# A macaron block with 64 experts: the planning of row blocks is spread over the expert stage before, and the blocks have 7 rows in place of 8

## The chip, the cores and the metric

One core of one Trainium2 chip. The metric is the device time of one execution of the program, in microseconds (us). All data are float32.

## The reference

The input x is 4 sequences of 1024 tokens with 128 features (4096 tokens, 32 tiles of 128). Three residual steps follow each other: half a mixture of experts, a causal attention, and half the same mixture again.

```python
def ffn(x):                       # 64 experts, each 128 -> 128 -> 128
    logits = xf @ expert_sel.T
    sel_val, sel_idx = top_k(sigmoid(logits), 4)
    gates = zeros(N, 64).at[arange(N)[:, None], sel_idx].set(sel_val)
    h = einsum('nd,kde->nke', xf, keys)
    return einsum('nke,kev->nv', relu(h) * gates[:, :, None], values)
x = x + 0.5 * ffn(layernorm(x))
x = x + attention(layernorm(x))   # one head of 128, causal, 1024 keys
x = x + 0.5 * ffn(layernorm(x))
```

## The kernel before, in words

**Halves and rounds.** The 32 tiles are two halves of 16 (`HT`). Each half goes through each mixture of experts by itself, so there are four rounds r = 0 to 3: 0 and 1 before the attention, 2 and 3 after it. The text calls their expert stages the first, second, third and fourth. `LAST` is 3.

**Routing.** For each round VectorE takes the four largest logits per token and works out a slot for each chosen pair of token and expert. Slots are sorted by expert, each expert begins at a multiple of 128. GpSimd scatters the token rows to a DRAM buffer `sorted_in` (L434, one indirect DMA for each tile and choice, 64 per round).

**An expert stage** (`experts`, L561 on TensorE, L870 on ScalarE, L1301 on VectorE) has `NG` = 32 groups g of four slot tiles. SP loads a group (L346, 256 KB). TensorE turns it (`turn`, L574), multiplies by the keys of the owning expert (`first`, L587) and by its values (`second`, L598). ScalarE copies between them (L877, L883, L891). VectorE copies the keys into `wk` (`stage`, L1316), two groups ahead, and may run up to three groups ahead of `first`. SP stores the result to `sorted_out` (L353). In step g each engine works on `turn(g+2)`, `first(g+1)`, `second(g)`. Part of the steps is a loop; the last `UNROLLED[r]` steps are written out. At g = 29 of stages 1 and 3 SP waits for the last scatter of the next round, issues the first four loads of the next stage, and only then stores groups 30 and 31.

**Bringing results back.** For rounds 0 to 2, GpSimd gathers the four result rows of each token (L450, 64 indirect DMAs per round) into a ring `yg` of eight tiles, once the last store of the stage has landed, and VectorE adds them with their gates (`combine`, L1274, one tile at a time in the second and fourth stage; `combine_two`, L1283, two tiles interleaved elsewhere). The gathers of round 2 (`gather(2)`) run beside the fourth stage: 14 tiles, then the block gathers, then the last 2 tiles.

**Round 3 ends in another way, by blocks.** Within a tile the rows of one expert lie one after the other in `sorted_out`, so they are fetched in blocks of `ROWS` = 8 neighbouring rows: at most `NB` = (512 + 64 x 7)/8 = 120 blocks for a tile. One indirect DMA for each tile (L462, `gather_blocks`) brings 120 blocks of 4096 bytes into `yblk`, which has eight places. For each tile and each j below 8 VectorE builds a matrix `picks` (L1249 and L1327) that holds, for each block, the gate of the token to which the block's row j belongs. TensorE then adds up the eight products (`join`, L666, 16 instructions in the trace per tile), and VectorE adds the sum to the residual (L1263).

**Planning the blocks** (`plan_blocks`, TensorE L617, VectorE L1181) stands in the 16 written-out steps of the third stage, k = 0 to 15. k 0 to 3: the gates of round 2. k 4: counts of rows, and the dense gates, of which ScalarE has made exp(-logit) (L863); VectorE makes 2(1 + e) and its reciprocal (L1192, L1205). k 5 to 7: blocks of each expert and tile, their first block and row. k 8 to 15: a `chart` of 128 columns of keys and 128 of gates for each tile, two tiles in a step (TensorE L637, L638), and `holder`, which says to which expert each block belongs (VectorE L1219, L1224).

**Spreading** stands between the third and the fourth stage. TensorE multiplies `holder` with the blocks' starts (L645, 16 matmuls), VectorE makes `row_key` and the row numbers for the block gathers from that (`place_blocks`, L1240). Then TensorE multiplies `holder` with `chart`, two tiles at a time (L653, 16 matmuls of 256 columns), in the two halves of PSUM pair `bank67`, and ScalarE copies each pair to `spread_out` in SBUF (L975, 128x512). VectorE picks tiles 0 to 3 before the first step of the fourth stage, 4 to 7 one row at a time in its 32 steps, and 8 to 15 after it. The joins use eight places in PSUM; from tile 8 on a join waits for the addition of the tile eight before it.

**The order at the end.** On VectorE: picks of 8 to 12, then joins 0 and 1, picks of 13, joins 2 and 3, and so on; joins 8 to 15; at last the combining of tiles 14 and 15 of round 2, and SP stores the last part of the result (L385).

The functions that the diff touches, with their line numbers:

Of the kernel before, what the change touches and what calls it, by code (L numbers as in the profile page):

```python
# [20 lines left out]
def moe_attention_macaron_kernel(nc, x, Wq, bq, Wk, bk, Wv, bv, expert_sel, keys, values, out):  # L21
# [4 lines left out]
    P = 128  # L26
# [24 lines left out]
    ROWS = 8  # L51
    NB = (P * TOP + E * (ROWS - 1)) // ROWS
    BUILT = 4
    PLANNED = 2 * BUILT
    LAST = ROUTES - 1
    UNROLLED = [UN, UN, 4 * UN, UN]
# [9 lines left out]
    with ctx:  # L66
# [38 lines left out]
        block_keys = sb("block_keys", [P, ROWS])  # L105
        iota_j = sb("iota_j", [E, NG * SG])
# [68 lines left out]
        holder = work[0:E, 2 * S:4 * S].rearrange("p (t n) -> p t n", n=P)  # L175
        chart = work[0:E, 4 * S:8 * S].rearrange("p (t n) -> p t n", n=2 * P)
        spread_out = xln[:, :, :].rearrange("p n d -> p (n d)").rearrange("p (t n) -> p t n", n=2 * P)
        picks = [work[:, t * ROWS * P:(t + 1) * ROWS * P].rearrange("p (j n) -> p j n", n=P) for t in range(HT // 2)]
# [7 lines left out]
        bank67 = pb("bank67", [P, 2, 512])  # L186

# [73 lines left out]
        halves_ready = sem("halves_ready")  # L261
        dense_ready = sem("dense_ready")
# [10 lines left out]
        spread_ready = sem("spread_ready")  # L273
# [13 lines left out]
        def skewed(eng, r, step, begin, rest):  # L287
# [6 lines left out]
            if r == 0:  # L294
                for g in range(UN):
                    step(g, g, g)
            first_turn = 1 if r == 0 else 0
# [101 lines left out]
        def _(gp):  # L399
# [17 lines left out]
            nc.gpsimd.memset(eps_c[:, :], EPS).then_inc(const_ready, 1)  # L417
            nc.gpsimd.iota(iota_ki[:, :], pattern=[[1, TOP]], base=0, channel_multiplier=0).then_inc(const_ready, 1)
# [54 lines left out]
            gather(2, range(HT - LAG))  # L473
            gather_blocks()
            gather(2, range(HT - LAG, HT))
# [3 lines left out]
        def _(pe):  # L479
# [36 lines left out]
            def route(r):  # L516
# [6 lines left out]
                else:  # L523
                    if r == 0:
                        pe.wait_ge(const_ready, 12)
# [35 lines left out]
            def experts(r, begin=True, rest=True):  # L561
# [41 lines left out]
                def step(g, n, u):  # L603
# [13 lines left out]
            def plan_blocks(k):  # L617
                if k == 4:
# [4 lines left out]
                elif k == 6:  # L623
                    pe.wait_ge(blocks_ready, 1)
                    nc.tensor.matmul(bank67[0:E, 1, 0:HT], upto[:, :], blocks_b[:, :], start=True, stop=True).then_inc(ends_mm, 1)
                elif k >= 8:
                    c = k - 8
# [11 lines left out]
                    last.then_inc(chart_mm, 1)  # L639

            def spread_blocks():
                pe.wait_ge(holder_ready, 1)
                pe.wait_ge(chart_ready, HT // 2)
                for t in range(HT):
                    last = nc.tensor.matmul(bank67[:, 0, 2 * t:2 * t + 2], holder[:, t, :], block_from[:, t, :], start=True, stop=True)  # L645
                last.then_inc(place_mm, 1)
                for c in range(HT // 2):
                    if c == 1:
                        pe.wait_ge(places_ready, 1)
                    elif c >= 2:  # L650
                        pe.wait_ge(spread_ready, c - 1)
                    for a in range(2):
                        last = nc.tensor.matmul(bank67[:, (c + 1) % 2, a * 2 * P:(a + 1) * 2 * P], holder[:, 2 * c + a, :],  # L653
                                                chart[:, 2 * c + a, :], start=True, stop=True)
                    last.then_inc(spread_mm, 1)

            def join(t):
                acc = (bank01, bank23, bank45, bank67)[t // 2 % 4][:, t % 2, 0:D]
                pe.wait_ge(picks_ready, t + 1)
                if t == 0:  # L660
                    pe.wait_ge(spread_ready, HT // 2)
                if t >= HT // 2:
                    pe.wait_ge(joined, t - HT // 2 + 1)
# [864 lines left out]
```

## Time and profile before

| what | us |
|---|---|
| three runs | 713.8, 715.55, 720.73 |
| median | 715.55 |
| the profiled execution, its own time | 716.32 |
| its span | 714.3 |
| busy in it: TensorE, GpSimd, VectorE, ScalarE | 526.3, 462.6, 383.8, 335.9 |
| mean granted clock of TensorE | 0.919 |

The span goes from the first to the last instruction of the profiled execution; 2.0 us of its own time lie around it. In the rows PE is TensorE, PEld its weight loads, DVE is VectorE, ACT ScalarE, POOL GpSimd, SP the engine that issues plain DMAs. PEclk is the granted clock of TensorE, where 1.00 is 2.4 GHz and 0.5 is 1.2 GHz. In a list in order of time the first number is the start in us, the second the duration; equal neighbours are merged (x8 is eight of them); brackets hold the idle time of the engine before it and what ended it. "issue" is time in which nothing that the profile shows was waited for.

### The profile page before, as it was taken

The numbers are of one execution on the slowest core, as the hardware profiler recorded it, in microseconds if no ns is written. First come the engines' busy times: TensorE is split into PE (matmuls) and PEld (weight loads), VectorE is DVE, ScalarE is ACT, GpSimd is POOL, SyncE is SP. The second block draws the span as 40 slices with busy tenths as digits, with TensorE's granted clock in tenths as the row PEclk, the third lists the DMA queues.
The fourth block names the chain that finished last, engine by engine and source line by source line (L and its number), as shares of the span: only waits on it lengthen the run. The fifth ranks groups of instructions, "written<-read, shape, count | busy, mean of one in ns | idle before, by whom it ended". The sixth has DMA issues, their size and how long they took to land.

```text
span 714.3 us, 14708 instructions
## 1 busy us (share of the span) xinstructions
PE 526.3 (74%) x3849; PEld 471.1 (66%) x3850; DVE 383.8 (54%) x1767; ACT 335.9 (47%) x676; POOL 462.6 (65%) x486
## 2 busy tenths in 40 slices
PE   3416000999959997589855798539999999999296
PEld 3314000999959996357643476529998879999286
DVE  5787700333314556357689556716359347767542
ACT  6032000777737765555634555315765326777000
POOL 2077777777737777777661777726777557773653
PEclk9999999999979999599976999858999959999599
DMA  8999712899758985211110111135886327997697
GB/s 319 355 313 381 322 51 91 264 286 286 242 174 279 289 273 178 67 52 52 49 53 12 53 53 52 52 107 182 288 286 206 132 87 233 276 293 228 176 253 190
DMA packets 81660, 134.55 MB, mean 188 GB/s; under 512 B 12560, under 2 KB 37712, under 8 KB 79568
## 3 DMA queue, kind: packets, MB, share of 16 engines
q1 hardware_dynamic: 64896, 96.75, 41.7%
q0 software_dynamic: 16640, 37.25, 17.7%
q8 instruction: 19, 0.31, 0.2%
q14 instruction: 25, 0.20, 0.1%
q10 hardware_dynamic: 80, 0.03, 0.0%
HBM read 64.78 MB, written 69.21 MB: 188 GB/s over the span
## 4 chain that ended last, share of the span: by engine, by line
PE 36%; POOL 32%; issue 15%; DVE 8%; DMA 6%; ACT 3%; SPq 0%; POOLq 0%; DVEq 0%; ACTq 0%
POOL sorted_in L434 17%; POOL yg L450 14%; PE bank L587 8%; PE bank L598 8%; PE bank L574 4%; DMA vals_sb<-sorted_out,restart 3%; PE bank L666 3%; PE bank L718 2%; PE bank L653 2%; PE bank L741 2%; DMA sorted_out<-yout 1%; DVE res L1292 1%; PE bank L731 1%; ACT xln L810 1%; DVE stats L1015 1%
## 5 line engine op out<-in xcount | busy, mean ns | idle before, releaser
L434 POOL DMA_INDIRECT sorted_in<-xln,pos x256 | 251.5, 983 | 138.5 <-issue 77.1
L450 POOL DMA_INDIRECT yg<-sorted_out,pos x192 | 186.8, 973 | 79.0 <-issue 68.6
L1316 DVE COPY wk<-keys_sb 128x128 f32 x512 | 88.2, 247 | 150.2 <-PE bank L587 129.1
L587 PE MATMUL bank<-sxT,wk 128*128 128x128 f32 x1024 | 140.8, 282 | 3.8 <-ACT sxT L877 3.0
L574 PE MATMUL bank<-ident,xin 128*128 128x128 f32 x512 | 81.3, 286 | 75.7 <-DMA xin<-sorted_in 52.3
L598 PE MATMUL bank<-vals_sb,hT 128*128 x1024 | 136.2, 276 | 0.0
L587 PEld LDWEIGHTS bank<-sxT,wk 128*128 128x128 f32 x1024 | 128.7, 197 | 6.1 <-ACT sxT L877 4.4
L598 PEld LDWEIGHTS bank<-vals_sb,hT 128*128 128x128 f32 x1024 | 125.5, 193 | 0.2
L877 ACT COPY sxT<-bank 128x512 f32<-128x512 f32 x128 | 75.6, 591 | 99.7 <-PE bank L574 99.5
L574 PEld LDWEIGHTS bank<-ident,xin 128*128 128x128 f32 x512 | 63.8, 148 | 78.2 <-issue 78.1
L891 ACT COPY yout<-bank 128x512 f32<-128x512 f32 x128 | 75.0, 586 | 53.3 <-PE bank L598 31.2
L883 ACT ACTIVATE hT<-bank 128x512 f32<-128x512 f32 x128 | 76.8, 600 | 33.5 <-PE bank L587 33.1
L500 PE MATMUL bank<-ident,xln 128*128 128x128 f32 x96 | 21.6, 367 | 52.8 <-ACT xln L810 52.8
L1274 DVE SCALAR_TENSOR_TENSOR res<-yg,gate,res (+1 forms) x120 | 42.4, 354 | 27.1 <-DVE res L1274 13.1
L500 PEld LDWEIGHTS bank<-ident,xln 128*128 128x128 f32 x96 | 14.9, 189 | 56.4 <-ACT xln L810 44.9
L810 ACT ACTIVATE xln<-res,shift,rstd 128x128 f32<-128x128 f32 x92 | 37.9, 483 | 6.3 <-DVE shift L1019 6.3
L718 PE MATMUL bank<-work 128*128 128x512 f32 (+3 forms) x96 | 36.5, 491 | 3.4 <-DVE xin L1379 1.7
L741 PE MATMUL bank<-xin,work 128*128 128x128 f32 x288 | 37.2, 275 | 0.0
L462 POOL DMA_INDIRECT vals_sb<-sorted_out,restart x16 | 20.2, 1266 | 23.2 <-issue 16.7
L741 PEld LDWEIGHTS bank<-xin,work 128*128 128x128 f32 x288 | 34.5, 192 | 0.0
L954 ACT COPY work<-bank 128x128 f32<-128x128 f32 (+7 forms) x32 | 20.3, 636 | 29.4 <-PE bank L731 29.4
L1418 DVE TENSOR_REDUCE nmax<-bank 128x1 f32<-128x128 f32 (+7 forms) x32 | 24.1, 753 | 11.6 <-PE bank L721 11.5
(156 smaller groups left out, 639.2 us busy)
## 6 DMA issues: line engine op xcount, KB each, us to landing
xin<-sorted_in SPq DMA_DIRECT2D x128, 256.0 KB
sorted_out<-yout SPq DMA_DIRECT2D x128, 256.0 KB
sorted_in<-work SPq DMA_DIRECT2D x16, 1024.0 KB, 12.7
sorted_in<-xln,pos POOLq DMA_INDIRECT x256, 2.2
yg<-sorted_out,pos POOLq DMA_INDIRECT x192
res<-in_L_attn_x_dram SPq DMA_DIRECT2D x8, 256.0 KB, 5.8
out_dram<-res SPq DMA_DIRECT2D x8, 256.0 KB, 3.4
vals_sb<-sorted_out,restart POOLq DMA_INDIRECT x16, 12.4
```

The lines of the kernel that those rows point to most:

```text
L434: nc.gpsimd.indirect_dma_start(out=Xs[h], out_offset=bass.IndirectOffsetOnAxis(ap=pos[:, t, k:k + 1], axis=0), in_=xln[:, t, :], in_offset ...
L450: nc.gpsimd.indirect_dma_start(out=yg[:, m % YR, k, :], out_offset=None, in_=Ys[h], in_offset=bass.IndirectOffsetOnAxis(ap=pos[:, h * HT + ...
L574: last = nc.tensor.transpose(bank01[:, s, q * P:(q + 1) * P], xin[:, u, q, :], ident[:, :])
L587: last = nc.tensor.matmul(bank23[:, s, q * P:(q + 1) * P], wk[:, u, q, :], sxT[:, s, q * P:(q + 1) * P], start=True, stop=True)
L598: last = nc.tensor.matmul(bank45[:, s, q * D:(q + 1) * D], hT[:, s, q * P:(q + 1) * P], vals_sb[:, bass.ds(e, 1), :].rearrange("p o d -> p ...
L718: last = nc.tensor.matmul(score_bank[j % 2][:, c, 0:n], QT[:, row, i * P:(i + 1) * P], KT[:, row, c * 512:c * 512 + n], start=True, stop=n ...
L741: last = nc.tensor.matmul(bank23[:, j % 2, 0:D], PT[:, j % 2, n * P:(n + 1) * P], V[:, row, n, :], start=(n == 0), stop=(n == i))
L810: last = nc.scalar.activation(xln[:, tile0 + q, :], res[:, tile0 + q, :], ACT.Identity, bias=shift[:, c, q:q + 1], scale=rstd[:, c, q:q + 1])
L877: nc.scalar.copy(sxT[:, u % 2, :], bank01[:, u % 2, :]).then_inc(sxT_ready, 1)
L883: nc.scalar.activation(hT[:, (u + 1) % 2, :], bank23[:, (u + 1) % 2, :], ACT.Relu).then_inc(h_ready, 1)
L891: nc.scalar.copy(yout[:, u % 2, :, :].rearrange("p q d -> p (q d)"), bank45[:, u % 2, :]).then_inc(y_ready, 1)
L1316: last = nc.vector.tensor_copy(wk[:, s, q, :], keys_sb[:, bass.ds(e, 1), :].rearrange("p o d -> p (o d)"))
```

## The change

- `ROWS` 8 becomes 7, so `NB` is 128 and a block has 3584 bytes. The division by 7 is a multiplication by 9363 and a shift by 16.
- 20 steps of the third stage are written out, not 16; the first four steps of the fourth stage are written out on every engine. Planning begins at k = 0 with the counts, and the gates of round 2 take k 0 to 2. The charts are at k 4 to 11, the placing matmuls at k 13 and 14 (eight tiles each), `place_blocks` at k 17 of VectorE, and the first two spreading pairs at k 16 and 17. Tile 0 is picked at k 19.
- The dense gates: ScalarE makes exp(-ln(2 + 2e)) right after its exponential; VectorE's two operations go.
- Only the gate half of each spread tile is copied to SBUF (`gates_out`, two copies of 128x128 per pair, on ScalarE); the key half is read by VectorE in PSUM. The pairs of tiles 4 to 7 are spread in the first two steps of the fourth stage, those of 8 to 15 after it. The joins have four places and wait for the addition four tiles before.
- `picks` of tiles 4 to 7 lie in `xln`, `holder` in the buffer of the logits.
- `combine` goes: in the second and fourth stage two tiles are combined together at the last step of each turn of four, interleaved, after the gathers of both.
- GpSimd gathers 15 tiles of round 2 before the block gathers, and one after them.

```diff
-    ROWS = 8
+    ROWS = 7
     NB = (P * TOP + E * (ROWS - 1)) // ROWS
+    ROWS_SHIFT = 16
+    ROWS_FACTOR = -(-2 ** ROWS_SHIFT // ROWS)
-    UNROLLED = [UN, UN, 4 * UN, UN]
+    UNROLLED = [UN, UN, 5 * UN, UN]
...
+        def spread_place(t):
+            bank = bank67 if t < HT // 2 else (bank01, bank23)[t // 4 % 2]
+            return bank[:, t // 2 % 2, t % 2 * 2 * P:(t % 2 + 1) * 2 * P]
+        def join_place(t):
+            return (bank45, bank67)[t // 2 % 2][:, t % 2, 0:D]
...
-            gather(2, range(HT - LAG))
+            gather(2, range(HT - 1))
             gather_blocks()
-            gather(2, range(HT - LAG, HT))
+            gather(2, range(HT - 1, HT))
...
@@ on TensorE
+                    if r == LAST and g in (0, 1):
+                        pe.wait_ge(picks_ready, BUILT // 2 * (g + 1))
+                        spread_two(BUILT // 2 + g)
...
+                elif k in (13, 14):
+                    half = k - 13
+                    if half == 0:
+                        pe.wait_ge(holder_ready, 1)
+                    pe.wait_ge(chart_ready, HT // 2 - 1 + half)
+                    for t in range(half * HT // 2, (half + 1) * HT // 2):
+                        last = nc.tensor.matmul(bank67[:, half, 2 * (t % (HT // 2)):2 * (t % (HT // 2)) + 2], holder[:, t, :],
+                                                block_from[:, t, :], start=True, stop=True)
+                    last.then_inc(place_mm, 1)
+                elif k in (16, 17):
+                    pe.wait_ge(places_ready, 1)
+                    spread_two(k - 16)
+            def spread_two(c):
+                for t in (2 * c, 2 * c + 1):
+                    last = nc.tensor.matmul(spread_place(t), holder[:, t, :], chart[:, t, :], start=True, stop=True)
+                last.then_inc(spread_mm, 1)
             def join(t):
                 pe.wait_ge(picks_ready, t + 1)
-                if t >= HT // 2:
-                    pe.wait_ge(joined, t - HT // 2 + 1)
+                if t < 2:
+                    pe.wait_ge(y_ready, NG * ROUTES)
+                elif t == 2:
+                    pe.wait_ge(picks_ready, 2 * BUILT)
+                elif t >= 4:
+                    pe.wait_ge(joined, t - 3)
                 pe.wait_ge(block_in[t], 16)
...
-            spread_blocks()
             experts(3)
+            for c in range(BUILT, HT // 2):
+                spread_two(c)
@@ on ScalarE
                     nc.scalar.activation(dense[:, :, :], lg[:, h * HT:(h + 1) * HT, 0:E], ACT.Exp, scale=-1.0).then_inc(gate_exp, 1)
+                    act.wait_ge(gate_exp, ROUTES)
+                    nc.scalar.activation(dense[:, :, :], dense[:, :, :], ACT.Ln, bias=two_c[:, 0:1], scale=2.0).then_inc(dense_log, 1)
+                    act.wait_ge(dense_log, 1)
+                    nc.scalar.activation(dense[:, :, :], dense[:, :, :], ACT.Exp, scale=-1.0).then_inc(dense_ready, 1)
...
+            def gates_out(c):
+                act.wait_ge(spread_mm, c + 1)
+                for t in (2 * c, 2 * c + 1):
+                    last = nc.scalar.copy(block_gates[t], spread_place(t)[:, P:2 * P])
+                last.then_inc(block_gates_out, 1)
@@ on VectorE
-                    if h == 1 and u % 2 == 1 and (g is None or g >= 0):
-                        tile_after(g, n, u)
+                    if h == 1 and u % UN == UN - 1 and (g is None or g >= 0):
+                        pair_after(g)
...
-            place_blocks()
             experts(3, rest=False)
-            for t in range(BUILT):
+            for t in range(1, BUILT):
                 pick_tile(t)
...
-            for t in range(HT - LAG, HT):
-                combine(2 * HT + t, t, t % 2)
+            combine_pair(2 * HT + HT - LAG, HT - LAG)
```

## Rows read from the trace of the kernel before

**Rows 1.** The chain that ended last, in order of time: start, us, what
```profile
382.41 2.11 DVE res L1292 x8
...
568.75 4.95 PE bank L645 x32
573.70 13.86 PE bank L653 x32
587.56 1.90 PE bank L574 x8
...
660.59 2.29 DMA sorted_out<-yout
...
664.96 9.56 DMA vals_sb<-sorted_out,restart
674.65 6.46 PE bank L666 x32
681.39 14.15 DMA vals_sb<-sorted_out,restart
695.68 12.76 PE bank L666 x112
```

**Rows 2.** Busy time of each engine in stretches; columns in the first line
```profile
core 0: us, PE busy (x) PEld busy (x) DVE busy (x) ACT busy (x) POOL busy (x), PEclk, DMA share, GB/s
...
568.00:588.00 20.00, 19.25 (x67) 15.82 (x68) 6.85 (x29) 4.51 (x8) 8.76 (x9) 0.57 0.33 103
...
596.00:661.00 65.00, 64.99 (x584) 64.72 (x581) 44.90 (x191) 47.16 (x87) 41.56 (x44) 1.00 0.89 266
...
681.40:695.50 14.10, 13.13 (x110) 12.31 (x108) 7.88 (x31) 0.00 (x0) 7.75 (x8) 1.00 1.04 250
```

**Rows 3.** End of the third expert stage, instructions in order of time
```profile
537.06 6.54 DVE L1205 RECIPROCAL nT<-nT 128x1024 f32<-128x1024 f32 x1
...
544.19 1.13 PE L587 MATMUL bank<-sxT,wk 128*128 128x128 f32 x8 [1.61 <-ACT sxT L877]
...
565.84 1.06 PE L598 MATMUL bank<-vals_sb,hT 128*128 x8
...
566.94 0.59 ACT L891 COPY yout<-bank 128x512 f32<-128x512 f32 x1 [1.29 <-PE bank L598]
...
568.48 1.76 SPq L346 DMA_DIRECT2D xin<-sorted_in  x4
...
576.81 0.98 POOL L450 DMA_INDIRECT yg<-sorted_out,pos  x1 [9.63 <-issue]
```

**Rows 4.** ScalarE at the start of the third expert stage
```profile
478.63 1.05 ACT L863 ACTIVATE nT<-lg 128x1024 f32<-128x1024 f32 x1
...
484.41 0.59 ACT L877 COPY sxT<-bank 128x512 f32<-128x512 f32 x1 [4.73 <-PE bank L574]
```

**Rows 5.** Gathers L450 in the second, then in the fourth expert stage: ns, starts
```profile
L450 POOL DMA_INDIRECT yg<-sorted_out,pos x65: 941/947/1072, 210.5 to 291.3; - x65
...
L450 POOL DMA_INDIRECT yg<-sorted_out,pos x56: 941/947/2970, 576.8 to 649.7; - x56
```

**Rows 6.** End of the second expert stage, in order of time
```profile
279.92 2.10 PE L598 MATMUL bank<-vals_sb,hT 128*128 x16
...
282.61 1.51 DVE L1274 SCALAR_TENSOR_TENSOR res<-yg,gate,res 128x128 f32<-128x128 f32 x4 [1.98 <-DMA yg<-sorted_out,pos]
...
291.32 0.95 POOL L450 DMA_INDIRECT yg<-sorted_out,pos  x1 [0.52 <-issue]
```

**Rows 7.** The tail, in order of time
```profile
659.83 1.15 PE L598 MATMUL bank<-vals_sb,hT 128*128 x8
...
664.96 5.68 POOL L462 DMA_INDIRECT vals_sb<-sorted_out,restart  x1 [14.28 <-issue]
...
708.67 2.93 DVE L1274 SCALAR_TENSOR_TENSOR res<-yg,gate,res 128x128 f32<-128x128 f32 x8
```

**Rows 8.** VectorE picks L1249 in a row, after the fourth expert stage
```profile
659.19 10.59 DVE L1249 SCALAR_TENSOR_TENSOR keys_sb<-xln,left 120x128 f32<-120x128 f32 x40
```

More of the change, by code:

```diff
@@ L293, in skewed @@
                 return
[L294 to L297, printed above, removed]
+            first_turn = 1 if r in (0, LAST) else 0
+            for g in range(first_turn * UN):
+                step(g, r * NG + g, g)
             with eng.Fori(first_turn, (NG - UNROLLED[r]) // UN) as i:
@@ L639, in plan_blocks @@
                     last.then_inc(chart_mm, 1)
[L641 to L655, printed above, removed]
+                elif k in (13, 14):
[10 more added lines that the diff above has]
+                    spread_two(k - 16)
@@ L664, in join @@
                 pe.wait_ge(block_in[t], 16)
                 for j in range(ROWS):
-                    last = nc.tensor.matmul(acc, picks[t][0:NB, j, :], yblk[t % (HT // 2)][0:NB, j, :],
+                    last = nc.tensor.matmul(join_place(t), picks[t][0:NB, j, :], yblk[t % (HT // 2)][0:NB, j, :],
                                             start=(j == 0), stop=(j == ROWS - 1))
@@ L891, in step @@
                         nc.scalar.copy(yout[:, u % 2, :, :].rearrange("p q d -> p (q d)"), bank45[:, u % 2, :]).then_inc(y_ready, 1)
+                    if r == LAST - 1 and g is not None and g - (NG - UNROLLED[r]) in (16, 17):
+                        gates_out(g - (NG - UNROLLED[r]) - 16)
+                    if r == LAST and g in (0, 1):
+                        gates_out(BUILT // 2 + g)
                     if r == 1 and g == NG - 2:
@@ L987, in _ @@
             experts(2, begin=False)
-            spread_blocks()
             experts(3)
+            for c in range(BUILT, HT // 2):
+                gates_out(c)
         @block.vector
@@ L1283, in combine_two @@
-            def combine_two(m):
-                for u in (m, m + 1):
-                    dve.wait_ge(gathered[u % 2], 16 * TOP * (u // 2 + 1))
-                start = me.count
-                for k in range(TOP):
-                    for u in (m, m + 1):
-                        if k:
-                            dve.wait_ge(dve_self, start + 2 * k - 1 + u - m)
-                        ins = nc.vector.scalar_tensor_tensor(res[:, u, :], yg[:, u % YR, k, :], gate[:, u, k:k + 1],
-                                                             res[:, u, :], ALU.mult, ALU.add)
+                nc.vector.tensor_tensor(res[:, HT + t, :], join_place(t), res[:, HT + t, :], ALU.add).then_inc(joined, 1)
@@ new lines, in combine_pair @@
+            def combine_pair(m, tile, ring=None):
+                for u in range(2):
+                    if isinstance(m, int):
+                        dve.wait_ge(gathered[u], 16 * TOP * (m // 2 + 1))
+                    else:
+                        dve.wait_ge(gathered[u], m * (16 * TOP // 2) + 16 * TOP)
+                start = me.count if me.loop_part is None else me.loop_part + me.count
+                for k in range(TOP):
+                    for u in range(2):
+                        if k:
+                            dve.wait_ge(dve_self, start + (2 * k - 1 + u))
+                        at = tile + u
+                        row = (yg[:, (m + u) % YR, k, :] if ring is None else
+                               yg[:, bass.ds(ring + u, 1), k, :].rearrange("p o d -> p (o d)"))
+                        ins = nc.vector.scalar_tensor_tensor(
+                            tile_of(res, at), row, gate[:, bass.ds(at, 1), k:k + 1].rearrange("p o d -> p (o d)"),
+                            tile_of(res, at), ALU.mult, ALU.add)
```

143 lines of the change are left out of this document (63 added, 80 removed).

## The prediction, made before the changed kernel was run

> **What bounds the kernel now.** I read the chain that ended last first, then the busy time by stretches, and then the timeline around the two places that the change touches. There is not one bound. The first two thirds of the span (scatters, first two expert stages, attention) are touched in one detail only. What is left are three places.
>
> First, the hole between the third and the fourth expert stage. The chain shows the placing matmuls (L645) for 4.95 us and the spreading matmuls (L653) for 13.86 us, and the fourth stage's first transposes start only at 587.56 [rows 1]. In that stretch TensorE counts as busy, but at a granted clock of 0.57, that is mostly the lower level of 1.2 GHz, where the stage that follows has 1.00 [rows 2]. Yet the data for the fourth stage were asked for long before: SP issued its first four loads at 568.48 [rows 3], right after the last scatter. So this hole of nearly 20 us is the block spreading itself.
>
> Second, GpSimd's gathers beside the fourth stage. They start at 576.81, after the last stores of the third stage have landed [rows 3], 56 of them run until 649.7 [rows 5], and then GpSimd sits idle for 14.28 us until the last store of the fourth stage has landed and the first block gather starts at 664.96 [rows 7]. So before the change TensorE is late and GpSimd waits. The reader should keep that 14.28 us in mind: it is all that a faster TensorE can win before GpSimd is the later one.
>
> Third, the tail: from 664.96 to the end, 49.3 us. The first block lands after 9.56 us, two joins follow at low clock (6.46 us), then block gathers are waited for (14.15 us from issue to landing), then seven joins run back to back in 12.76 us, then eight combining steps and the last store [rows 1, 7].
>
> **The third expert stage, on TensorE.** Its last `second` starts at 565.84 and the last result copy ends at 566.94 + 0.59 = 567.53 [rows 3].
> - Added: the placing matmuls, the same 32 instructions, now in two steps: 4.95 us if they cost there what they cost now [rows 1]. I take 4.8.
> - Added: two of the eight spreading pairs, 8 of the 32 instructions of L653. 13.86/32 = 0.433 us each at a clock of 0.57 [rows 1, 2]; at a clock of 1.00 I estimate half, 0.22. That is 1.8 us here (3.5 if the clock stays low).
> - Moved ahead: the chart of the last step stood behind the last `second`; it is now before it. With its copy it fills the 1.85 us from 565.84 + 1.06 to the first placing matmul at 568.75 [rows 1, 3]; the matmuls are a little over half of that: +1.0 us.
> - Removed: VectorE's reciprocal of 6.54 us, which held back the staging of weights; TensorE then stood still 1.61 us, 1.9 us with what hung on it [rows 3].
> - ScalarE takes the reciprocal over as a logarithm and an exponential of the same 128x1024 tile: 2 x 1.05 us plus two waits on itself, about 2.3 us, right behind the 1.05 us exponential. The cover is the 4.73 us in which it then waits for the next transposes [rows 4]. Without that cover it would cost 2.3 us. Worth nothing here.
> - VectorE's plan starts four steps earlier, with the reciprocal and the 2x+2 gone and one multiplication more (about 0.2 us). Even parts 2 and 3 of the gates together are under the 2.2 us of one step. ScalarE's copies of the gate halves (two per pair, half the width of before) stand behind its result copy; the two pairs may hold the next sxT copy some tenths. I take nothing.
> Sum: +4.8 + 1.8 + 1.0 - 1.9 = +5.7 us, so the last `second` starts at 571.6 (bounds: 568, if the small matmuls hide; 576, if each new wait between the engines costs some tenths).
>
> **When the fourth stage's data come.** SP puts its store of the third last group ahead of the loads. That group's result would be ready at about 569.8, so the loads are issued at 570.0 and not at 568.48: +1.5 us. The gathers need the stores that follow; they started 8.33 us after the loads (576.81 - 568.48) [rows 3], which gives 578.3 (577 to 581). TensorE's first transposes can start at about 573.5, 14 us earlier than before. SP's queue holds nothing else.
>
> **What is late next: GpSimd.** TensorE took 73.4 us from 587.56 to its last result at 659.83 + 1.15 = 660.98 [rows 1, 7]. From 573.5 that would be 647. But now each pair of tiles is combined at the last step of a turn and waits for the gathers of both; behind that wait on VectorE stand the weight copies of the next steps, and TensorE waits for these. VectorE is two to three steps ahead, which absorbs about 6 us, not more. The second expert stage shows this state in this very trace: gathers from 210.5, TensorE's last matmuls end at 279.92 + 2.10 = 282.0, 71.5 us after the first gather [rows 5, 6]. The gathers' pace there is (291.3 - 210.5)/64 = 1.26 us; in the fourth stage (649.7 - 576.8)/55 = 1.325 us, for some single ones take up to 2.97 [rows 5]. The change puts one more tile (4 gathers) ahead of the block gathers, 60 in all: 60 x 1.26 to 60 x 1.325 = 75.6 to 79.5 us after 578.3, that is 653.9 to 657.8. By TensorE's side: 578.3 + 71.5 to 75.3 = 649.8 to 653.6, and 4.0 us from there to the first block gather as now (660.98 to 664.96): 653.8 to 657.6. Both sides agree. I take 656.0: **-9.0 us**. What else moved here is hidden by it: the picks of tiles 1 to 3 (21 x 0.265 = 5.6 us on VectorE [rows 8]) and two spreading pairs (1.8 us) at the start of the stage, and four pairs after its end (3.5 us at full clock, 7 at half), which have the 9.56 us until the first block lands. Of the 14 us that TensorE gains, 5 are lost to GpSimd's gathers.
>
> **The tail.** Each block is now 128 rows of 3584 bytes in place of 120 of 4096: 459 KB for 491 KB (-6.7%), and seven matmul pairs per join for eight (-12.5%).
> - From the first landing (674.65) to the tenth (681.39 + 14.15 = 695.54), 20.9 us, the DMA engines are full: share 1.04, 250 GB/s [rows 1, 2]. By bytes this shrinks by 1.4 us, by matmuls 2.6 us.
> - The seven joins back to back: 12.76 x 1/8 = -1.6 us [rows 1]. None of these joins waited for its data, and half of the late row gathers are gone, so the data should keep up; if they don't, this term is 0.
> - The last combining: 8 instructions with a wait each take 2.93 us [rows 7]; interleaved in pairs 8 take 2.11 [rows 1]: -0.7 us.
> - The order of picks: eight tiles (56 picks) stand between the last combining of the loop and the joins. 10.59/40 = 0.265 us each [rows 8], now one operand from PSUM; no row has this form, so bounds: 0.265 and 0.35 (the duration of one alone). Five tiles, 35 picks, must be ready before the first join is read, 9.3 to 12.3 us from about 657, that is 666 to 669; the first block lands at 656.0 + 9.56 = 665.6 and is joined by 668.5. Near, but nothing is late by more than a microsecond. Only four join slots remain for eight; VectorE reads a join in 0.29 us, so TensorE should not meet this. Worth nothing.
> - The 5.68 us of the first block gather [rows 7] I keep: nothing in the change explains it away.
> Sum: -2.0 - 1.6 - 0.7 = **-4.3 us** (-3 to -6).
>
> The Trainium skill, page "DMA: Bandwidth & Descriptors", section "Why a DMA increments its semaphore by 16 and not by 1", says that the engines used for one transfer follow from its count of rows: the largest number up to 16 that divides it. By that rule 120 rows sit on 15 engines with 8 rows each and 128 rows on 16 with 8 each, so that each engine's load would fall by 12.5% and not by 6.7%, and the first term above would be -2.6 where bytes alone give -1.4. No row here shows single engines.
>
> **The early detail.** In the second stage the last pair is combined after one wait (at 282.61) where one tile was; ScalarE's last copy, the last store and the first gather of the next round (291.32, only 0.52 us idle) hang behind it [rows 6]. Eight steps at 2.11 for four at 1.51: **+0.7 us** (0 to 1.5); the gathers behind run without a pause, so it should stay.
>
> **Sum.** -9.0 - 4.3 + 0.7 = -12.6 us. The profiled execution took 716.32 us for a span of 714.3; so 701.7 of span and 703.7 us. The median of the three runs, 715.55, is 0.8 us below the profiled one and all three lie between 713.8 and 720.7, so I leave it at 703.7.
>
> **Rivals.**
> A. The first block gather is quick, because GpSimd comes to it from the last row gather without a long pause, where it now takes 5.68 us after 14.28 us idle [rows 7]. For it: no other gather of the tail takes over 1 us. Against: the gather at 576.81, also after a long pause (9.63 us), took 0.98, so the pause is not the cause [rows 3]. 4.7 us less: 699.0. Chance 0.13.
> B. TensorE stalls more than in the second stage, because VectorE carries picks and double combining beside the wait, and the third stage ends late as well. Each turn late by 0.7 us gives 5 us: 708.7. For it: VectorE is at 44.90 of 65 us already [rows 2]. Chance 0.17.
> C. The work only moves: the new steps in the third stage each wait on another engine (plan, place, spread, copy, pick form one chain over three engines in six steps), so that the fourth stage starts at 583 or later. Then 4 us before the gathers' limit and the tail remain: 710 to 713, about 712. Against: VectorE is two to three steps ahead there. Chance 0.07.
> D. Slower than before. TensorE, now made to wait for gathers in every turn of the fourth stage, is granted the lower clock, as it was in the hole (0.57 [rows 2]). A step of 2.2 us would take 4.4, of which some 0.4 hide behind the gathers' pace of 2.5 to 2.65 per step: 1.8 us each. The gain of 12.6 us is used up at 7 such steps; with half of the 32 steps the time is 703.7 + 29 = 733. For it: TensorE's share in the stage falls from 1.00 to about 0.87. Against: in the second stage, paced by gathers in the same way, TensorE ended only 71.5 us after the first gather [rows 6], which slow steps would not allow. Chance 0.04.
>
> **Chances.** My forecast has 0.59, A 0.13, B 0.17, C 0.07, D 0.04. One per cent (7 us) is about what a measurement of this kernel can tell from no change. Faster by over 1% (below 708.4): all of the forecast and A, and about 0.8 of B, 0.86 together; within 1%: the rest of B and C, 0.10; slower: D, 0.04. The range: 697 takes in A and the small end of the tail, 710 takes in B and a start of gathers at 581.
>
> **What the next profile would show.** Right: no L645 or L653 block between the stages; fourth-stage transposes near 573.5; first gather of that stage near 578; VectorE's combining waits for gathers of several us in total; GpSimd without a long pause before the first block gather near 656; joins of about 1.6 us. Wrong: a third stage that ends after 576; a granted clock below 0.9 in the fourth stage; gathers that pause; picks well above 0.35 us; the first join reads later than 670 because of the picks.

## The result, and the profile after

The changed kernel takes 694.38 us (median of 4 runs, 692.70 to 696.68), the kernel before 717.02 us (median of 4 as well) on the same chip: ratio 0.9685, 95% interval 0.9622 to 0.9747. I had forecast 703.7 with a range of 697 to 710, so the time lies 2.6 us below the range, although the direction was right. The profiled execution has a span of 690.9 us; it was 714.3, so 23.4 us went where I had counted 12.6.

The changed kernel's timeline from the end of the third expert stage on (start, duration, instruction, idle time before it):

```profile
569.08 1.81 SPq L357 DMA_DIRECT2D xin<-sorted_in  x4
...
569.98 2.10 PE L610 MATMUL bank<-vals_sb,hT 128*128 x16
571.93 1.27 PE L586 MATMUL bank<-ident,xin 128*128 128x128 f32 x8
...
576.32 1.06 PE L610 MATMUL bank<-vals_sb,hT 128*128 x8
577.68 0.97 POOL L462 DMA_INDIRECT yg<-sorted_out,pos  x1 [11.08 <-issue]
...
652.13 1.01 POOL L462 DMA_INDIRECT yg<-sorted_out,pos  x1 [0.30 <-issue]
654.05 0.94 POOL L474 DMA_INDIRECT vals_sb<-sorted_out,restart  x1 [0.91 <-issue]
...
652.76 9.12 DVE L1282 SCALAR_TENSOR_TENSOR keys_sb<-bank,left,prod 128x128 f32<-128x128 f32 x35
```

The hole is gone: the fourth stage's transposes (L586) stand right behind the last `second` (L610), where 21.7 us lay between their starts before [rows 1, 3]. GpSimd no longer has the pause of 14.28 us before its first block gather, and that gather (L474) takes 0.94 us and not 5.68 [rows 7]. The end of the chain of waits (start, us, what):

```profile
654.05 4.47 DMA vals_sb<-sorted_out,restart
658.65 27.15 PE bank L683 x224
686.03 1.92 DVE res L1310 x7
```

All 16 joins (L683) run as one block without a wait for data, where before two DMA waits of 9.56 and 14.15 us stood in the chain beside 19.22 us of joins [rows 1]. The windows of the changed kernel:

```profile
core 0: us, PE busy (x) PEld busy (x) DVE busy (x) ACT busy (x) POOL busy (x), PEclk, DMA share, GB/s
568.00:588.00 20.00, 19.43 (x148) 17.28 (x149) 11.70 (x62) 12.90 (x27) 7.88 (x9) 1.00 0.76 232
596.00:649.00 53.00, 51.20 (x458) 50.77 (x457) 29.83 (x141) 37.32 (x69) 40.20 (x43) 1.00 0.88 263
658.70:673.00 14.30, 14.30 (x111) 14.30 (x112) 10.36 (x41) 0.00 (x0) 10.48 (x12) 0.86 0.98 352
```

The reader is to see 352 GB/s at a share of 0.98, where the kernel before moved 250 at 1.04 [rows 2]; and a clock of 1.00 where the hole was (0.57).

By pieces of the span: up to the first block gather 10.9 us are gained (664.96 to 654.05), and behind it 12.5 (49.3 to 36.85). I had 8.3 (the 9.0 less the 0.7 of the early detail) and 4.3. The experiments look for the causes of the two differences, 2.6 and 8.2 us.

### The profile page after: what moved, and what is told of

Its sections match the earlier page's. It is cut to its first block, busy times and chain, and to the rows that moved or that the text cites. A ratio compares the mean times of both kernels' runs of the same rounds, so it can differ in the third digit from the quotient of the medians.

```text
span 690.9 us, 14587 instructions
## 1 busy us (share of the span) xinstructions
PE 511.0 (74%) x3813; PEld 457.5 (66%) x3818; DVE 366.0 (53%) x1752; ACT 338.2 (49%) x686; POOL 454.9 (66%) x487
## 4 chain that ended last, share of the span: by engine, by line
PE 34%; POOL 29%; issue 15%; DVE 9%; DMA 8%; ACT 4%; SPq 1%; DVEq 0%; ACTq 0%; POOLq 0%
POOL sorted_in L446 18%; POOL yg L462 11%; PE bank L599 6%; PE bank L610 6%; DMA sorted_out<-yout 5%; PE bank L683 4%; PE bank L586 3%; PE bank L758 3%; PE bank L735 3%; DVE res L1310 2%; PE bank L748 2%; ACT xln L828 1%; PE bank L524 1%; DVE stats L1040 1%; PE bank L512 1%
## 5 line engine op out<-in xcount | busy, mean ns | idle before, releaser
L462 POOL DMA_INDIRECT yg<-sorted_out,pos x192 | 184.8, 962 | 81.8 <-issue 71.3
L1335 DVE COPY wk<-keys_sb 128x128 f32 x512 | 90.4, 259 | 165.4 <-PE bank L599 148.2
L610 PE MATMUL bank<-vals_sb,hT 128*128 x1024 | 136.2, 277 | 0.3 <-issue 0.3
L586 PE MATMUL bank<-ident,xin 128*128 128x128 f32 x512 | 81.2, 285 | 74.6 <-DMA xin<-sorted_in 51.8
L610 PEld LDWEIGHTS bank<-vals_sb,hT 128*128 128x128 f32 x1024 | 125.4, 193 | 0.8 <-issue 0.5
L586 PEld LDWEIGHTS bank<-ident,xin 128*128 128x128 f32 x512 | 63.0, 147 | 77.8 <-issue 76.8
L1310 DVE SCALAR_TENSOR_TENSOR res<-yg,gate,res (+1 forms) x192 | 53.2, 348 | 44.0 <-DMA yg<-sorted_out,pos 43.7
L969 ACT ACTIVATE work<-bank,nmax 128x128 f32<-128x128 f32 (+7 forms) x32 | 23.8, 744 | 11.3 <-DVE nmax L1437 11.2
## 6 DMA issues: line engine op xcount, KB each, us to landing
sorted_in<-work SPq DMA_DIRECT2D x16, 1024.0 KB, 12.4
```

The lines of the kernel that those rows point to most:

```text
L462: nc.gpsimd.indirect_dma_start(out=yg[:, m % YR, k, :], out_offset=None, in_=Ys[h], in_offset=bass.IndirectOffsetOnAxis(ap=pos[:, h * HT + ...
L586: last = nc.tensor.transpose(bank01[:, s, q * P:(q + 1) * P], xin[:, u, q, :], ident[:, :])
L610: last = nc.tensor.matmul(bank45[:, s, q * D:(q + 1) * D], hT[:, s, q * P:(q + 1) * P], vals_sb[:, bass.ds(e, 1), :].rearrange("p o d -> p ...
L1310: ins = nc.vector.scalar_tensor_tensor(tile_of(res, at), row, gate[:, bass.ds(at, 1), k:k + 1].rearrange("p o d -> p (o d)"), tile_of(res, ...
L1335: last = nc.vector.tensor_copy(wk[:, s, q, :], keys_sb[:, bass.ds(e, 1), :].rearrange("p o d -> p (o d)"))
```

## The experiments

Each change is made to the kernel before or to the changed kernel, as said. Each ratio, with its 95% interval in brackets, is against the kernel before, timed beside the run (medians of 716.99, 717.06 and 718.04 us). "..." marks lines left out. Starts and durations are those of one profiled execution of each kernel.

**1 and 2. The rows per block gather, in the kernel before:** 128 in place of 120, and 112 in the second.

```diff
-    NB = (P * TOP + E * (ROWS - 1)) // ROWS
+    NB = 128
```

> The kernel before with one number changed: NB 128 in place of 120, so each block gather asks for 128 rows of 4096 bytes (the eight extra blocks belong to no token, their picks are zero). Theory R (the count of rows decides: 120 rows are moved badly, 128 well): although 6.7% more bytes move, the first block gather takes about 1 us on GpSimd and not 5.7, a gather lands in about 6 to 7 us and not 12.4, the joins run back to back at 1.79 us, and the span falls by 7 to 9 us, to about 706. Theory S (the size of a row decides, 3584 bytes against 4096): the tail stays as it is or gets 1 to 2 us longer, span 714 to 716.

> The kernel before with NB 112: 112 rows of 4096 bytes, as many bytes as the changed kernel moves; blocks above 112 of a tile are left out of the result. Theory R in the form that a multiple of 16 rows is what counts: as fast as 128 rows or slightly faster, landing 6 us or less, span about 705 to 706. R in the form that only a full 128 rows are moved well: landing near 12 us, span 712 to 714. Theory S (bytes alone): the 20.9 us from the first to the tenth landing shrink by 6.7%, span about 712.

Measured: 714.51 (0.995, 0.9922 to 0.9979) and 714.70 (0.9958, 0.9929 to 0.9987). By the medians both more rows and fewer rows are 2.3 to 2.5 us faster than the 716.99 beside them, and not the 7 to 9 us that I had expected of 128. The gathers themselves (ns min/median/max; issue to landing, us), first with 128 rows, then with 112:

```profile
L462 POOL DMA_INDIRECT vals_sb<-sorted_out,restart x16: 935/939/6488, 667.6 to 695.1; - x16
...
DMA to landing us min/median/max: 5.2/6.2/9.8
```

```profile
L462 POOL DMA_INDIRECT vals_sb<-sorted_out,restart x16: 912/915/6070, 664.2 to 691.1; - x16
...
DMA to landing us min/median/max: 5.3/8.4/9.5
```

With 120 rows the median landing is 12.4 us after the issue. While gathers are queued, the windows show (one line each of 120 rows, 128 rows, 112 rows):

```profile
674.70:690.00 15.30, 15.12 (x108) 14.80 (x109) 6.91 (x27) 0.00 (x0) 9.70 (x10) 0.82 1.03 253
```

```profile
677.50:690.00 12.50, 12.49 (x87) 12.50 (x88) 5.20 (x20) 0.00 (x0) 8.10 (x10) 0.77 0.99 378
```

```profile
673.80:690.00 16.20, 16.20 (x123) 16.20 (x124) 8.08 (x31) 0.00 (x0) 10.00 (x12) 0.84 1.02 284
```

So a gather of 120 rows of 4096 bytes moves at 253 GB/s where one of 128 rows moves at 378, both at a share near 1. The transfers were the bound. A join took 12.76/7 = 1.82 us where seven ran back to back [rows 1], so joins without a wait use 491,520/1.82 = 270 GB/s of 120-row blocks; 253 is less than that, while 112 rows need 252 and have 284, and 128 need 288 and have 378. Without the bound of the transfers the joins are the bound, 31.60 and 31.36 us in one block, which is why only 2.5 us come out of a landing twice as quick. The first gather stays slow in both (6.49 and 6.07 us), which is the other part of what I had expected and did not get. Why 120 rows move so slowly, and 112 in between, no run here shows.

**3, 4 and 5. The parts of the change by themselves**, from the changed kernel. The first has 8 rows and 120 blocks, the second 128 blocks:

```diff
-    ROWS = 7
-    NB = (P * TOP + E * (ROWS - 1)) // ROWS
+    ROWS = 8
+    NB = 120
...
+                        pick_rows(BUILT + g % UN, 7)
```

> The changed kernel with blocks of 8 rows and 120 blocks, so only the spreading of the plan and what goes with it is left. Both theories: landing 12 us again, first block gather near 5.7 us if that belongs to the 120 rows and near 1 us if it belonged to the long pause of GpSimd before it. By my prediction's terms the start of the block gathers stays at about 654; the span is 701 to 704, or 4 to 5 us less if the pause was the cause.

> The changed kernel with blocks of 8 rows and 128 rows in each gather. Theory R: only TensorE's eighth matmul pair per join comes back, 16 x 0.22 = 3.6 us, plus 4 picks: span 694 to 696. Theory S: like the run with 8 rows and 120 blocks, 701 to 704.

The third keeps 7 rows, with `NB = 120`; it leaves the blocks above 120 of a tile out:

> The changed kernel with 120 rows of 3584 bytes in each gather (blocks above 120 of a tile are left out of the result). Theory R (rows that are a multiple of 16 are moved well, others badly, whatever their size): landing near 10 to 12 us, joins wait for data, 2 to 3 us longer than the changed kernel, 696.5 to 697.5. Theory S: as the changed kernel, landing 6 us.

| kernel | median us | ratio (95%) |
|---|---|---|
| spreading alone, 8 rows, 120 blocks | 701.57 | 0.9767 (0.9703 to 0.9831) |
| 8 rows, 128 blocks | 698.13 | 0.9716 (0.9654 to 0.9779) |
| 7 rows, 120 blocks | 697.10 | 0.9709 (0.9675 to 0.9743) |
| the change, 7 rows, 128 blocks | 694.38 | 0.9685 (0.9622 to 0.9747) |

The intervals of neighbours overlap, so the steps of 3 to 4 us rest on the chains of waits too. Spreading alone, with its first block gather and the picks beside it:

```profile
653.33 10.41 DVE L1282 SCALAR_TENSOR_TENSOR keys_sb<-bank,left,prod 120x128 f32<-120x128 f32 x40
654.34 0.99 POOL L474 DMA_INDIRECT vals_sb<-sorted_out,restart  x1 [0.63 <-issue]
```

```profile
654.34 6.04 DMA vals_sb<-sorted_out,restart
660.51 15.58 PE bank L683 x112
676.38 13.89 DMA vals_sb<-sorted_out,restart
690.40 3.88 PE bank L683 x32
```

8 rows and 128 blocks:

```profile
653.38 4.72 DMA vals_sb<-sorted_out,restart
658.23 30.66 PE bank L683 x256
```

7 rows and 120 blocks:

```profile
655.77 5.25 DMA vals_sb<-sorted_out,restart
661.16 10.96 PE bank L683 x70
672.40 11.89 DMA vals_sb<-sorted_out,restart
684.42 6.50 PE bank L683 x56
```

Both kernels with 120 rows have a DMA wait of 12 to 14 us among the joins, both with 128 have none. With seven rows in both, the median landing is 10.3 us with 120 rows and 6.0 with 128, so it is the number of rows and not their size that counts. Spreading gives 15.4 us of the 22.6, 128 rows 3.4, and seven rows 3.7, the last as 30.66 of joins become 27.15; taken in the other order, seven rows give 4.5 and 128 rows 2.7. The first block gather is quick already with spreading alone (0.99 us), with 120 rows and beside 40 picks, so its 5.68 us belonged neither to the 120 rows nor to the count of picks.

**6 and 7. Is the slow first block gather a matter of the pause before it?** That is rival A's reason. In the kernel before, GpSimd was kept at work until shortly before it; from the changed kernel, a quarter of the gathers was taken out (which also tells what the gathers cost the fourth stage):

```diff
@@ the kernel before, ahead of gather_blocks
+            gp.wait_ge(places_ready, 1)
+            for _ in range(11):
+                me.did(nc.gpsimd.memset(mask[:, :, :], 0.0))
+                me.wait()
@@ the changed kernel, in gather
-                    for k in range(TOP):
+                    for k in range(TOP if r < 2 else 3):
```

> The kernel before, with GpSimd kept busy by 11 memsets of a buffer no longer used (about 1.1 us each) between its last row gather and its wait for the last store. In three kernels built on the one before, the first block gather took 5.7, 6.5 and 6.1 us after a pause of about 14 us; in three built on the changed one it took 0.95 us after 0.9 us. Theory P (the pause makes the first gather slow): it takes about 1 us now and the time falls by 4 to 5 us. Rival Q (something else of the earlier structure, as the two tiles gathered late or the spread done in one piece): it stays at 5.7 us and the time is as before.

> The changed kernel, but only three of the four row gathers of each tile of the third round are issued (45 in place of 60 ahead of the block gathers; the fourth row added is an old one, so the result leaves its true value out). My prediction's theory (the gathers set the fourth stage's end): TensorE ends that stage 5 us earlier or more, near 644. Rival (TensorE ran nearly freely already, the trace of the changed kernel shows one halt of 2 us near 634): only 2 us earlier, 647. Theory P adds: GpSimd now pauses about 15 us before the first block gather, so this takes 5 to 6 us and the time is 2 to 3 us longer than the changed kernel's, in spite of less work. Without P it is 2 us shorter.

Measured: 722.58 (1.0078, 1.0046 to 1.011) and 691.80 (0.9648, 0.9609 to 0.9686). The first, then the second:

```profile
651.65 11.20 POOL L476 MEMSET mask<- 128x1024 bf16 x11
670.38 6.30 POOL L462 DMA_INDIRECT vals_sb<-sorted_out,restart  x1 [7.53 <-DMA sorted_out<-yout]
...
665.23 10.59 DVE L1253 SCALAR_TENSOR_TENSOR keys_sb<-xln,left 120x128 f32<-120x128 f32 x40
```

```profile
573.77 1.25 PE L589 MATMUL bank<-ident,xin 128*128 128x128 f32 x8
...
647.48 2.10 PE L613 MATMUL bank<-vals_sb,hT 128*128 x16
...
653.53 0.94 POOL L477 DMA_INDIRECT vals_sb<-sorted_out,restart  x1 [16.55 <-issue]
```

Slow after half the pause (7.53 us), quick after the longest one (16.55 us): the pause is not the cause. (The first kernel is slower because its last store landed later, 670.38 for 664.96. The added operations did that: beside them, 651.65 to 662.85, groups of four weight copies (L1320) of VectorE took 2.15 to 3.35 us, where 0.64 is usual, and TensorE then stood still for 2.46 us before 659.95.) The second kernel's fourth stage takes 649.58 - 573.77 = 75.8 us on TensorE where the changed kernel's takes 649.31 - 571.93 = 77.4 and the kernel before 73.4: so the full gathers cost it 1.6 us. (I had expected 5 us, or 2; the end itself, 649.58, came no earlier than 649.31, because this execution's stage began 1.8 us later.) The 1.6 us are in the main one halt of the changed kernel:

```profile
635.56 1.13 PE L599 MATMUL bank<-sxT,wk 128*128 128x128 f32 x8 [1.80 <-ACT sxT L899]
```

The copy named there was done at 634.82. What ended just before 635.56 were VectorE's weight copies (634.55 + 0.91 = 635.46), which stood behind a combining that had waited 3.23 us for its gathers: the way of waiting that I had forecast, but once and not all along the stage. The other 2.4 us are the two steps that hold a spreading pair, 3.43 us long where a plain one has 2.22 (L610 starts at 576.32, 579.75, 583.18, 585.40). Nor does the block gather start much earlier with a quarter of the gathers gone: 653.53 for 654.05, for then the last store is waited for. The edit shown also lowers the counts that VectorE and GpSimd wait for.

What had the slow gathers in common? Each ended 0.81 to 0.86 us behind VectorE's unbroken run of 40 picks: 670.64 behind 659.19 + 10.59 = 669.78 before [rows 7, 8], 676.68 behind 675.82 in the kernel above, and likewise with 128 and 112 rows. In the changed kernel a run of 35, and with spreading alone one of 40, stands beside quick gathers, but there the picks read their keys in PSUM, while before they read both tables in SBUF. This was theory V: a long run of VectorE instructions with both operands in SBUF holds the gather back until it is over.

**8 and 9. Theory V.** In the changed kernel, the picks from SBUF again; in the kernel before, a short run:

```diff
@@ the changed kernel, pick_rows
+                keys_at = spread_place(t)[0:NB, 0:P] if t < HT // 2 else block_gates[t][0:NB, :]
@@ the kernel before, pick_tile
-                for j in range(ROWS):
+                for j in range(ROWS if t < HT // 2 or t > HT // 2 + 4 else 1):
```

> The changed kernel, in which the picks of the last 8 tiles read their first operand from the gates' table in SBUF instead of the spread keys in PSUM (the comparison with the real keys is left out, so the picks pick the wrong slots; their count, shape and place in the order are the same). Theory V (a long run of VectorE picks with two operands in SBUF holds GpSimd's block gather back until the run is over): the first block gather starts at 654 as before, lasts until some 0.85 us behind the last of the picks, so about 8 us in place of 0.94, its first rows land at about 666.5 in place of 658.5, and the time is 7 to 8 us longer, about 702. Rival (the slow gather has to do with something else in the kernel before, and not with where the picks read): 0.95 us, first rows at 658.5, and 694.4.

> The kernel before, in which tiles 8 to 12 build one pick in place of 8 each (the other 35 are left out; the matmuls read what stands in their buffers). What is left of the picks at the end of the fourth stage is 5, then 24 for the last three tiles. Theory V: nothing unbroken runs on VectorE beside the first block gather, or only the 24 of the last tiles (6.3 us from 660.5, so done at 666.9 in place of 669.8), and the gather lasts 1 us or ends at about 667.7 in place of 5.68 us and 670.6; between 3 and 4.7 us are gained, 712 to 714. Rival (a cost of the first block gather as such): 5.7 us and 717.

Measured: 701.24 (0.978, 0.9739 to 0.982) and 713.73 (0.9922, 0.9892 to 0.9952). The first of the two, VectorE and GpSimd, then its chain:

```profile
653.17 9.27 DVE L1283 SCALAR_TENSOR_TENSOR keys_sb<-prod,left 128x128 f32<-128x128 f32 x35
...
656.13 7.13 POOL L474 DMA_INDIRECT vals_sb<-sorted_out,restart  x1 [2.12 <-issue]
```

```profile
656.13 10.29 DMA vals_sb<-sorted_out,restart
666.56 27.23 PE bank L683 x224
```

The kernel before with five picks in place of 40:

```profile
659.36 1.40 DVE L1249 SCALAR_TENSOR_TENSOR keys_sb<-xln,left 120x128 f32<-120x128 f32 x5
...
665.55 0.99 POOL L462 DMA_INDIRECT vals_sb<-sorted_out,restart  x1 [13.74 <-issue]
```

The operand's place alone brings the slow gather back (0.94 to 7.13 us, again until 0.82 us behind the last pick) and costs 6.9 us by the medians. (In the profile the block gathers also begin 2.1 us later, 656.13 for 654.05; that much is scatter, for in experiment 11, whose kernel is unchanged up to there, they begin at 656.12 too. Against that profile the span is 6.8 us longer.) Taking the run away removes it (5.68 to 0.99) after the same long pause. The second gained 4.3 us against the 718.04 of the kernel before beside it, near the better end of the 3 to 4.7, since the other 24 picks came in eights between the joins (2.2 us each), beside which no gather took over 0.99 us. So theory V stands for these runs. The Trainium skill, page "SBUF — State Buffer", section "SBUF: two separate sides", says that VectorE (with two SBUF inputs, against a GpSimd operation that reads SBUF) and GpSimd share a pair of ports as an exclusive lock; the trace agrees as to which picks hinder and which don't. How the lock passes from one instruction to the next in a run isn't shown here: in the kernel before, two gathers that began 0.54 and 1.82 us into a run of 16 picks took 0.98 and 0.96 us, and only the third, at 579.35, took 2.02 until 0.81 us behind the run; one of 2.97 us, at 590.45, ended 1.5 us behind another run of 16 (587.67 to 591.96), amid weight copies and single picks, so there the rule of the 0.8 us doesn't fit:

```profile
576.27 4.29 DVE L1249 SCALAR_TENSOR_TENSOR work<-xln,left 120x128 f32<-120x128 f32 x16 [0.25 <-ACT xln L975]
...
578.09 0.96 POOL L450 DMA_INDIRECT yg<-sorted_out,pos  x1 [0.30 <-issue]
579.35 2.02 POOL L450 DMA_INDIRECT yg<-sorted_out,pos  x1 [0.30 <-issue]
```

**10. The pairs of the early detail.** Tiles combined one at a time, in the changed kernel:

```diff
-                    if h == 1 and u % UN == UN - 1 and (g is None or g >= 0):
+                    if h == 1 and u % 2 == 1 and (g is None or g >= 0):
...
-                        pair_after(g)
+                        tile_after(g, n, u)
```

> The changed kernel with the tiles of the second and the fourth stage combined one at a time, as the kernel before does it, the order of the spreading and the blocks kept as changed. By the prediction the pairs cost 0.7 us early (a longer run of VectorE at a step's edge) and give 0.7 at the end, and those at the end stay pairs here: 693.7. Rival (the pairs of these stages stand beside waiting and cost nothing): 694.4, and no difference. In the profile the second stage's last copy of an expert's output at 287.6 and the first steps of the fourth stage tell it, where two steps of 3.4 us stand in place of 2.2: single tiles should leave them at 2.2 to 2.8.

Measured: 694.66 (0.9687, 0.9647 to 0.9727): no difference. From the first gather of the second stage to the 65th it is 209.8 to 291.04 = 81.2 us in the changed kernel, 209.2 to 290.71 = 81.5 here, and 80.8 before [rows 5, 6]. So the early term is +0.4 at most, and single tiles don't take it back. My second sign was a misreading: the steps of 3.4 us stay, for they are the spreading pairs'.

**11 and 12. What the end still holds.** VectorE's combining of the last pair ahead of the last two joins; then also matmuls that nobody reads between the spreading and the first join:

```diff
+                if t == HT - 2:
+                    combine_pair(2 * HT + HT - LAG, HT - LAG)
                 join(t)
-            combine_pair(2 * HT + HT - LAG, HT - LAG)
...
+            pe.wait_ge(y_ready, NG * ROUTES)
+            for _ in range(12):
+                nc.tensor.matmul(bank45[:, 0, 2 * P:4 * P], holder[:, 0, :], chart[:, 0, :], start=True, stop=True)
```

> The changed kernel with the last combining (tiles 14 and 15 of the third round, 2.2 us on VectorE) put ahead of the last two joins' additions. If TensorE's joins set the end of the tail and VectorE has 1.27 us free beside each, the end comes 1.9 to 2.2 us earlier, about 692. If the last gathers (issued at 674.8 to 678.6) land later than 681, VectorE waits and it is no gain or a loss.

> The changed kernel with two edits: the combining of the last pair ahead of the last two joins instead of behind the first of them (as tried before, worth 0.85 us inside the profile), and 12 matmuls of 256 columns, whose result nobody reads, between the last spreading matmul and the first join. Theory (the first two joins, which run at the lower clock because TensorE stood idle for 9 us before them, cost about 1.5 to 2 us over the others): joins 25 to 25.5 us in place of 27.15, all cores' clock at the higher level from the first join on, and with the earlier combining about 691.5 to 692.5. Rival (the lower clock of the first joins doesn't come from the idle time, or the end is bound by the transfers, whose share is 0.98 until 673): 694.

Measured: 694.35 (0.9686, 0.9657 to 0.9714) and 691.61 (0.9651, 0.9616 to 0.9686). The first, of which I had expected 1.9 to 2.2 us, is no gain in the times; inside its profile the tail from the first block gather is 0.85 us shorter (36.0 for 36.85). In the second the first joins run at full clock; one window of the changed kernel, then of this one, and its joins:

```profile
658.60:661.60 3.00, 2.95 (x14) 2.98 (x15) 3.00 (x13) 0.00 (x0) 2.09 (x4) 0.50 1.01 318
```

```profile
658.60:661.60 3.00, 2.08 (x16) 1.74 (x15) 3.00 (x13) 0.00 (x0) 2.17 (x3) 1.00 0.92 280
```

```profile
659.44 1.80 PE L683 MATMUL bank<-vals_sb,work 128*128 128x128 f32 x14 [0.64 <-DMA vals_sb<-sorted_out,restart]
661.52 4.93 PE L683 MATMUL bank<-vals_sb,work 128*128 128x128 f32 x42 [0.28 <-DVE keys_sb L1285]
...
672.54 12.67 PE L683 MATMUL bank<-vals_sb,keys_sb 128*128 128x128 f32 x112
```

The joins take 685.21 - 659.44 = 25.8 us for 27.15, so 1.4 us come from the clock, with 0.28 us given back to the picks, now late by a little. The medians say 2.8, and the profile agrees: from the first block gather (655.08) to the end it is 34.1 us for 36.85, of which 1.4 are the joins, 1.1 what stands behind them (4.0 us for 5.1, the earlier combining) and 0.2 the first landing. The intervals of the two kernels overlap, so the size is not sure to better than a microsecond or two. By its median it is the quickest of all these kernels.

## Why the prediction was wrong, step by step

- **The third stage: right in its sum.** Its last `second` was forecast for 571.6 and starts at about 571.0 (half of the 2.10 us from 569.98); loads 569.08 for 570.0, first gather 577.68 for 578.3, transposes 571.93 for 573.5. Of its terms, the placing matmuls took 3.7 us in the chain (I had 4.8) and the two spreading pairs 2.1 (1.8).
- **The fourth stage: the bound right, 1.9 us too dear.** The block gather came at 654.05, not 656.0: 0.6 us from the start, 1.3 because the 60 gathers kept the pace of 1.26 (none over 1.05 us) and I had gone to the middle of 1.26 and 1.325. "5 are lost to GpSimd's gathers" was wrong: TensorE's end came 11.7 us earlier of 15.6 us at its start, 1.6 lost to gathers and 2.4 to the spreading pairs, which I had called hidden. Part of the 1.9 us is luck: in the profiles of seven kernels of the experiments that are the same up to there or nearly so the first block gather comes between 653.38 and 656.13.
- **The 5.68 us that I kept: the step that failed, 4.7 us.** "Nothing in the change explains it away" was untrue: the picks' first operand moves from SBUF to PSUM. Rival A had the size and the wrong reason. The row was there: two gathers of 2.02 and 2.97 us that began beside runs of picks in the fourth stage, which I took as scatter.
- **The tail's transfers and joins: mis-sized, 7.1 us for 3.6.** I scaled 20.9 us by bytes and matmuls. What counted was the number of rows: 128 move at 352 to 378 GB/s, 120 at 253, so that the transfers stop holding the joins up and these run unbroken. By the rule of the Trainium skill that the prediction cites (page "DMA: Bandwidth & Descriptors", section "Why a DMA increments its semaphore by 16 and not by 1"), 128 rows are better than 120 by one engine in sixteen, about 7% at one row size. The measured rates differ by 49%, and 112 rows, which that rule also puts on 16 engines, have 284 GB/s: direction confirmed, size not; the measurement decides.
- **The last combining: right,** 2.93 to 2.18 us. Picks in a row take 0.26 us with an operand in PSUM too.
- **The early detail: +0.4 at most for +0.7.** (The rows that I named, 2.11 less 1.51, give 0.6.) It doesn't show in the starts that follow, because the second stage's first gather came 0.7 us earlier in this execution (209.8 for 210.5 [rows 5]).

The excess: 1.9 + 0.7 (the early term, which no start shows) + 4.7 + 3.5 = 10.8 us, which is 23.4 - 12.6. It is that of one profiled execution, 692.71 us long; by the medians it is 9.3 us (703.7 for 694.38). Rivals B to D didn't come: the fourth stage started at 571.93, its clock is 1.00, and the waits for gathers cost TensorE 1.6 us.

## What to carry to other kernels

A slow instance of an otherwise even instruction is to be explained before it is kept in a sum: lay it beside what every other engine does until it ends, for here the gather ended 0.81 to 0.86 us behind the end of VectorE's run in five kernels. Beside GpSimd's indirect DMAs, feed long runs of VectorE from PSUM, or break them up. Before a full DMA queue is scaled by bytes, try the same gather with another number of rows: 128 rows landed here in half the time of 120.

## What the runs showed of the hardware that I had not expected

- 40 VectorE instructions with two SBUF operands held one indirect DMA for 5.7 to 6.5 us, 35 of them for 7.1; the same run with one operand in PSUM held none.
- Gathers of 4096-byte rows, several under way, share 0.99 to 1.03: 253 GB/s with 120 rows, 284 with 112, 378 with 128; issue to landing 12.4, 8.4 and 6.2 us. The share alone doesn't tell a slow queue from a quick one. Why the count of rows matters so much is open.
- TensorE, without work for 5.69 us before the first join (652.96 to 658.65), began it at the lower clock (0.50, 1.2 GHz); with matmuls in that gap it stood at 1.00.
- GpSimd can hold VectorE up as well: beside 11 memsets, 1.02 us each, four weight copies took 2.15 to 3.35 us and not 0.64.
